# Causal attention: the values of two key tiles together at every fourth score step, with eight probability buffers

## The edit

The values of two key tiles are computed together after every fourth score step, instead of those of one tile after every second step. HELD, the number of probability buffers, goes from 6 to 8, and LAG from 5 to 7. A new constant CLOSE = 4 keeps the step at which the output of an item is copied, and its events are planned, where it was.

```diff
--- before.py
+++ after.py
@@ -1384,8 +1384,9 @@
             return ctx.enter_context(nc.semaphore("gq_" + n))
 
         AHEAD = 6
-        HELD = 6
-        LAG = 5
+        HELD = 8
+        LAG = 7
+        CLOSE = 4
         TURN_AFTER = 4
         PICK_BEFORE = 8
         BY_DVE = 5
@@ -1528,7 +1529,7 @@
             ahead(at_s, None)
             UPTO.append(len(EVENTS))
             at_s += 150 + 2 * (CH - lo_q(ITEMS[i][0], kt)) * 0.85
-            if i and S == FIRST[i] + LAG - 1:
+            if i and S == FIRST[i] + CLOSE:
                 due.append((at_s + 2500, ("o", i - 1)))
                 if i - 1 in LAST_OF:
                     due.append((at_s + 4500, ("back", ITEMS[i - 1][0])))
@@ -1818,10 +1819,11 @@
                     score(pe, S)
                     events_pe(pe, half, upto)
                     u = upto
-                    if S % 2 and S >= LAG:
-                        values(pe, (S - LAG) // 2)
+                    if S % 4 == 3 and S >= LAG:
+                        for B in ((S - LAG) // 2, (S - LAG) // 2 + 1):
+                            values(pe, B)
                 events_pe(pe, u, BODY)
-                for B in range((NS - LAG + 1) // 2, NS // 2):
+                for B in range((NS - LAG + 3) // 2, NS // 2):
                     values(pe, B)
                 events_pe(pe, BODY, NE_)
 
@@ -1847,7 +1849,7 @@
                     u = upto
                     exps(act, S)
                     i = STEPS[S][0]
-                    if i and S == FIRST[i] + LAG - 2:
+                    if i and S == FIRST[i] + CLOSE - 1:
                         copy_out(act, i - 1)
                 copy_out(act, NI - 1)
```

## The computation

```python
scores = jnp.einsum('bqhd,bkhd->bhqk', q, k) / np.sqrt(HD)
causal = jnp.tril(jnp.ones((s, s), dtype=bool))
scores = jnp.where(causal[None, None], scores, jnp.finfo(scores.dtype).min)
attn = jax.nn.softmax(scores, axis=-1)
ctx = jnp.einsum('bhqk,bkhd->bqhd', attn, v).reshape(b, s, H * HD)
attn_out = ctx @ Wo
```

## Baseline

| what | value |
|---|---|
| time, median of 3 runs | 2074.27 us (2072.07 to 2074.87) |
| profiled execution, its own time | 2067.28 us |
| its span | 2065.5 us |
| TensorE matmuls busy | 1827.9 us (88%) |
| VectorE busy | 1637.8 us (79%) |
| ScalarE busy | 1186.5 us (57%) |
| first and last values matmul | 1469.5 and 1885.7 us |
| values matmuls (line 1775) | 1280, busy 154.2 us |

### One profiled run, no edit

One profiled execution on the slowest core, in us unless ns is written; L12 is line 12 of the kernel. 1 busy time (PEld: TensorE's weight loads), 2 busy tenths in 40 slices (PEclk: granted clock), 3 DMA queues, 4 the chain that ended last, 5 costly groups with the idle time before them and its releaser, 6 DMA issues. The chain is left out here.

```text
span 2065.5 us, 33104 instructions
## 1 busy us (share of the span) xinstructions
PE 1827.9 (88%) x12722; PEld 731.9 (35%) x12722; DVE 1637.8 (79%) x2652; ACT 1186.5 (57%) x1621; POOL 348.8 (17%) x210
## 2 busy tenths in 40 slices
PE   5995555899999999999999999996988999996998
PEld 2663442333333333333333333223322222333665
DVE  6666976898888888888888888786798999874666
ACT  2331216776676676767767677552466677774222
POOL 3000003321322213222133131001500000001110
PEclk9996677999999999999999999998799999998999
DMA  1000000000000000000000000002000000000001
GB/s 54 3 2 12 0 18 25 1 1 1 1 1 1 1 1 1 1 1 1 1 1 1 1 1 1 1 1 70 1 1 1 1 1 2 1 2 2 16 24 29
DMA packets 11149, 14.68 MB, mean 7 GB/s; under 512 B 2160, under 2 KB 9072, under 8 KB 10480
## 3 DMA queue, kind: packets, MB, share of 16 engines
q1 hardware_dynamic: 10992, 12.56, 1.9%
HBM read 11.50 MB, written 1.05 MB: 6 GB/s over the span
## 5 line engine op out<-in xcount | busy, mean ns | idle before, releaser
L1242 DVE TENSOR_TENSOR ca_acc<-ca_acc,ca_prob 128x1024 f32<-128x1024 f32 x480 | 651.3, 1357 | 84.5 <-ACT ca_prob L1195 54.7
L1195 ACT ACTIVATE ca_prob<-ps,ca_shift 128x1024 f32<-128x1024 f32 x512 | 542.0, 1110 | 152.1 <-PE ps L1136 152.1
L1146 PE MATMUL ps<-ca_prob,ca_v 128*64 128x512 f32 x2048 | 496.3, 605 | 0.0
L1784 ACT ACTIVATE gq_prob<-ps 128x1024 f32<-128x1024 f32 (+3 forms) x320 | 273.2, 896 | 116.4 <-PE ps L1755 63.9
L1128 PE MATMUL ps<-ca_qhh,ca_kT 128*128 128x512 f16 x1024 | 270.7, 383 | 20.4 <-ACT ca_prob L1195 15.2
L1688 DVE TENSOR_REDUCE gq_part<-ps 128x1 f32<-128x512 f32 x384 | 240.9, 683 | 24.5 <-PE ps L1631 23.5
L1146 PEld LDWEIGHTS ps<-ca_prob,ca_v 128*64 128x64 f32 x2048 | 124.5, 136 | 256.5 <-issue 255.4
L1631 PE MATMUL ps<-gq_k,gq_qall 64*128 64x512 f16 (+3 forms) x640 | 192.1, 365 | 25.4 <-DVE gq_part L1688 14.4
L1082 POOL TENSOR_TENSOR ca_rnorm<-ca_norm,ca_minus_half 128x16 f32<-128x16 f32 x32 | 115.2, 3601 | 521.5 <-DVE ca_norm L1054 521.5
L1136 PE MATMUL ps<-ca_qlo,ca_kT 64*128 64x512 f16 x1024 | 156.3, 384 | 0.0
L1775 PE MATMUL ps<-gq_prob,gq_v 128*32 128x512 f32 (+3 forms) x1280 | 154.2, 555 | 0.5 <-ACT gq_o L1790 0.5
(11 more groups left out here) (274 smaller groups left out, 2329.8 us busy)
## 6 DMA issues: line engine op xcount, KB each, us to landing
ex_wgu<-in_mx_wgu SPq DMA_DIRECT2D x8, 256.0 KB, 2.7
ca_w<-in_ca_w SPq DMA_DIRECT2D x1, 1536.0 KB, 6.0
la_masks<-in_la_masks SPq DMA_DIRECT2D x1, 1040.0 KB, 5.2
x<-in_x SPq DMA_DIRECT2D x4, 256.0 KB, 3.6
gq_cos<-in_gq_cos SPq DMA_DIRECT2D x1, 1024.0 KB, 5.8
gq_sin<-in_gq_sin SPq DMA_DIRECT2D x1, 1024.0 KB, 7.0
ex_wd<-in_mx_wd SPq DMA_DIRECT2D x8, 128.0 KB, 2.7
out<-x SPq DMA_DIRECT2D x4, 256.0 KB, 2.5
```

What stands on the lines that cost most here:

```text
L1146: last = nc.tensor.matmul(psO[c % 2][j * DH:(j + 1) * DH, :], v[n % 2][:, kt, j * DH:(j + 1) * DH], prob[:, G % HELD, j, :], start=(kt == ...
L1195: nc.scalar.activation(prob[:, G % HELD, :, :], psS[G % 2], ACT.Exp, bias=shift[:, 0:1], scale=1.0 / (K_UP * Q_UP)).then_inc(probs, 1)
L1242: nc.vector.tensor_tensor(a, a, prob[:, G % HELD, :, :], ALU.add).then_inc(added, 1)
L1784: nc.scalar.activation(prob[:, S % HELD, :, a:CH], psS[S % 2][:, :, a:CH], ACT.Exp, scale=SC).then_inc(probs, 1)
```

## Forecast, written ahead of the run

VectorE was taken to bound the middle of the causal attention and TensorE its last 146 us. Terms of +4, +12 and -6 us gave net +10 us, so 2084 us, range 2066 to 2098.

## Timing with the edit

The edit cost 2.7% of the run time.

The changed kernel takes 2131.53 us (median of 4 runs, 2124.15 to 2140.72) against 2073.17 us before on the same chip (median of 4 runs, 2071.68 to 2074.87). The medians lie 58 us apart; the estimated ratio is 1.0272, with a 95% interval of 1.0246 to 1.0299.

What follows compares the result with a forecast made beforehand.

Steps and rivals of the forecast that it cites:

- VectorE starves behind the pair for 0.7 us: In causal attention's middle stretch, a second values group adds about 0.85 us and idles VectorE about 0.7 us per pair.
- Only the middle stretch pays, and the last part gives 6 us back: Causal attention: +12 us in the widest items' 120 us, an estimated +4 in the 120 before, -6 in the last 146.
- less saturated: The 120 us before the widest items were taken as less saturated, losing an estimated 4 us.
- The exponentials wait for nothing new: In causal attention, exponentials and output copies keep their step and wait for nothing new; no time was added for them.
- The saved switch: Half the switches between score and values shapes on TensorE go: 0.21 us per pair, 17 us at most over 79 pairs.

## Review

### Why the prediction was wrong

The stage is the causal attention, from its first exponential to its last values matmul. A pair is two values groups in one go, the values of two key tiles. VectorE takes row maxima out of three banks, ScalarE takes exponentials out of two score banks, and TensorE fills both.

The main cause of the measured 58 us: a pair keeps TensorE away from both helpers for 1.9 us, and with some 0.4 us more until the next maxima result and 0.6 us until the next score this is longer than the work that is left in their banks when it begins. At one full-width pair VectorE had 1.42 us left and ScalarE 0.76 us, and they sat idle for 0.86 and 1.75 us. Over the stage VectorE waits 101.1 us for TensorE instead of 48.3, ScalarE 162.3 instead of 114.2, and the stage takes 481.5 us instead of 425.3. With the values put back to one tile at a time, and the eight buffers and the longer lag kept, the kernel took 2076.3 us against 2075.5 us before. With VectorE's maxima taken over half the columns in both kernels, pairing cost the stage 23.9 us instead of 56.2; with the exponentials over half the columns as well, 6.4 us. The times 2131.5 and 2073.2 us lie 58 apart, where 10 were forecast (2084, at most 2098).

**VectorE starves behind the pair for 0.7 us: right, somewhat small.** The trace of the changed kernel has 0.86 us behind a full-width pair, and a median of 0.95. With maxima placed between the two groups VectorE worked through the second one; the kernel took 2103.3 us, and 25 of the stage's 56 us came back, some of them perhaps by the clock, which rose too.

**Only the middle stretch pays, and the last part gives 6 us back: wrong.** The forecast was +4 us for the first 120 us, +12 us for 120 us of the widest items, -6 us for the last 146 us. By counting exponentials, the first 96 steps took 183.1 us instead of 156.9, the 128 steps of the widest items 176.5 instead of 153.7, and the last 95 steps 115.4 instead of 109.2: +26, +23 and +6 us. The step that failed is the one that turned the helper's busy share into slack: VectorE 90% busy in the first part (54.38 of 60 us) was taken for "less saturated", and 52.44 of 60 us in the last for a stretch that TensorE paces. A gap is not filled by slack that comes before it: banks can't be filled further than full. Nor did the last part gain anything from fewer switches; TensorE was busy there for 98.1 of 115.4 us, against 100.0 of 109.2 before. The sum also left out the stage's first 40 us, and gave the widest items 120 us where they took 154.

**The exponentials wait for nothing new: wrong, and this is the term that was missing.** No semaphore was added, that much is true, but the score that ScalarE waits for is issued behind both values groups. ScalarE's idle time for scores rose from 114.2 to 162.3 us, with 1.75 us behind one pair. With the maxima cut in both kernels, the pairs still cost 23.9 us and ScalarE's waits still grew by 23.6 us: it sat for 1.60 us through a pair, then did four exponentials in a row, 3.77 us, and the third score had to wait for a bank. Halving the exponentials there took away 17.5 us. The prediction weighed the helper with the higher busy share only; ScalarE, 45 of 60 us busy, looked free.

**The clock: not thought of.** The granted clock over the stage fell from 0.956 to 0.915. The missing share (length times one minus the mean clock) is 41 us, against 19 before, so the lower clock can account for some 22 of the 56 us at most, an estimate from these two traces. In the first 96 steps, where the clock was 0.81 instead of 0.89, 17 us more are missing than before, and 7 us more in the widest items; so much of the +26 us of the first part may be the clock's. It struck hard where it fell on a pair: 3.21 us of array and 3.57 us of idle ScalarE. Before this fall TensorE had run single maxima matmuls with gaps of 0.2 to 0.35 us between them; that these gaps bring the fall is not shown. The clock alone is not the source of the loss: with maxima placed between the two groups of each pair it was 0.95 over the stage, and the stage was still 31 us longer than before. Extra matmuls that kept it at 1.00 from 1620 us on (again 0.95 over the stage) shortened the stage by 10 us only, to 471.3 us (2125.6 us in all). Its own cost isn't separated. With the maxima cut, pairing adds only 3 us to the missing share, so up to 19 of the 32 us that went away by that cut can be the clock's and not VectorE's waits. The Trainium skill describes such a case in "TensorE: Matmul & The Clock Gate", section "A second HAM failure mode: psum-queue depth-cycling": a kernel that cycles through result banks idles briefly between groups, the clock goes back and forth, and throughput falls. The rows here agree, with 1.00 at 1618 us and 0.53 two microseconds later.

**The saved switch: right in size, worth nothing that shows.** 0.2 us per pair was read at the end of the stage before; a pair takes 1.92 us where two groups take 1.06 to 1.07 each. Times 79 that is 16 us of array time, and even with both helpers' work cut, the pairs lost 6.4 us: TensorE's busy time fell by 1.3 us only (355.0 to 353.7) and its idle time rose from 15.0 to 22.7 us. Where the rest of the 16 us went stays open. The Trainium skill says in "TensorEngine Tiling (Array Packing)", section "Key Properties", that a change of tiling mode drains the engine; the 0.2 us agree with that.

### What to carry to other kernels

Before lumping work on the engine that feeds others, compare the length of the lump, and the time until the next result behind it, with what each consumer still holds in its banks when the lump begins. Full banks (number of banks times the time of one read) are only the upper bound. Do it for every consumer, not only for the busiest. Here VectorE's 3 x 0.6 us just covered a group of 1.07 us with the refill behind it and could not cover 1.9 us. ScalarE's 2 x 1.0 us look long enough for 1.9 us, but at the pair described above one of the two was done when it began and the other already begun, and ScalarE lost 1.5 to 1.75 us at the full-width pairs shown. The Trainium skill's "Perfetto Trace Analysis", section "Optimization Strategy", says that the same gap repeating on the engine that should be saturated can mean too few buffers; here the lump made three banks too few, with 0.86 us at a full-width pair. An average busy share below 100% doesn't show that such a gap is free.

### What the runs showed of the hardware that was not expected

The stretch ahead of the change varies by more than some effects that one looks for. Two kernels with the same code up to the causal attention (both with maxima and exponentials over half the columns, the first without and the second with pairs) had in the first 200 us:

```profile
0.00:200.00 200.00, 156.48 (x2657) 96.96 (x2657) 118.72 (x364) 55.21 (x87) 16.05 (x8) 0.86 0.07 19
```

```profile
0.00:200.00 200.00, 167.28 (x2645) 102.09 (x2645) 109.97 (x315) 53.77 (x84) 16.05 (x8) 0.81 0.05 16
```

The second has the lower clock, is behind in VectorE's instructions (315 against 364), and stays 12.7 us behind until the stage begins. Executions of the kernel before spread from 2063.6 to 2084.5 us in the last comparison, with mean clocks of 0.943 down to 0.931, on the whole the slower the lower. Four of the five profiled kernels with pairs entered the stage late (1474.6 to 1479.7 us) and none of the four without (1460.4 to 1466.9). Of the four executions with both cuts and pairs, three lie within 0.4 us of each other, the profiled late one among them. Whether this is chance, or whether the later code has a part in it, these runs don't settle. A stage is therefore best measured by its own first and last instruction, and in more than one execution.
